# Opening row statistics in one run, 28 unread matmuls before the first rows, and two tiles' maxima before each step's first guess

**Trace summary.** One profiled execution on the slowest core, in us unless ns is written; L12 is line 12 of the kernel. 1 busy time (PEld: TensorE's weight loads), 2 busy tenths in 40 slices (PEclk: granted clock), 3 DMA queues, 4 the chain that ended last, 5 costly groups with the idle time before them and its releaser, 6 DMA issues.

```text
span 2908.7 us, 41204 instructions
## 1 busy us (share of the span) xinstructions
PE 2717.8 (93%) x11912; PEld 2006.5 (69%) x11912; DVE 2195.6 (75%) x5114; ACT 1731.4 (60%) x3180; POOL 125.5 (4%) x170
## 2 busy tenths in 40 slices
PE   4599999999999489999999999999998999999998
PEld 3377777777777256656566666666666888888886
DVE  4477777777777588889888988888984387776673
ACT  2678878878874767777777777687753411111110
POOL 0000000000000001100001010101011000000000
PEclk9799999999999699999999999999999999999999
DMA  1021111121121101111101011111111022222220
GB/s 51 30 72 50 61 62 49 56 67 49 52 69 40 60 26 39 41 39 41 52 28 53 29 51 38 41 38 41 38 42 64 24 76 77 78 98 76 76 78 29
DMA packets 40464, 151.17 MB, mean 52 GB/s; under 512 B 5921, under 2 KB 19680, under 8 KB 40032
## 3 DMA queue, kind: packets, MB, share of 16 engines
q1 hardware_dynamic: 40288, 149.53, 14.8%
HBM read 142.70 MB, written 3.41 MB: 50 GB/s over the span
## 4 chain that ended last, share of the span: by engine, by line
DVE 36%; PE 32%; DVEq 16%; issue 12%; ACT 2%; ACTq 1%; DMA 1%; POOLq 0%; POOL 0%; SPq 0%
PE bank_l L649 10%; PE bank_t L644 10%; DVE cand L1024 6%; DVE tops L1259 6%; DVE a_buf L1015 6%; DVEq L971 5%; DVE a_buf L1091 4%; PE bank_s L516 4%; PE bank_xa L470 3%; DVEq L1226 2%; DVEq L1213 2%; DVE ranked L1031 1%; DVE col_part L1234 1%; DVEq L1236 1%; DVEq L1035 1%
## 5 line engine op out<-in xcount | busy, mean ns | idle before, releaser
L516 PE MATMUL bank_s<-fb,ring 128*128 128x512 f32 x1352 | 619.9, 594 | 0.0
L516 PEld LDWEIGHTS bank_s<-fb,ring 128*128 128x128 f32 x1352 | 252.5, 190 | 244.5 <-issue 234.9
L470 PE MATMUL bank_xa<-xs,tr 128*128 128x256 f32 x1352 | 325.7, 382 | 10.5 <-ACT tr L662 10.5
L516 PE MATMUL bank_s<-xs,ring 128*128 128x257 f32 x1352 | 326.0, 379 | 0.0
L470 PE MATMUL bank_xa<-xa,tr 128*128 128x256 f32 x1352 | 321.1, 379 | 0.0
L470 PEld LDWEIGHTS bank_xa<-xa,tr 128*128 128x128 f32 x1352 | 251.8, 189 | 86.7 <-issue 55.2
L644 PE MATMUL bank_t<-fb,e 128*128 128x258 f32 x1352 | 299.0, 380 | 1.3 <-ACT fb L662 1.3
L649 PE MATMUL bank_l<-xa,kq 128*128 128x257 f32 x1352 | 297.9, 379 | 2.1 <-DVE kq L1362 2.1
L470 PEld LDWEIGHTS bank_xa<-xs,tr 128*128 128x128 f32 x1352 | 247.6, 189 | 60.8 <-ACT tr L662 29.7
L900 ACT ACTIVATE a_buf<-a_buf 128x3328 f32<-128x3328 f32 x26 | 77.4, 2977 | 356.3 <-DVE a_buf L1355 356.3
L649 PEld LDWEIGHTS bank_l<-xa,kq 128*128 128x128 f32 x1352 | 255.9, 189 | 40.1 <-DVE kq L1362 2.5
(11 more groups left out here) (216 smaller groups left out, 4005.6 us busy)
## 6 DMA issues: line engine op xcount, KB each, us to landing
ring<-in_adj_t SPq DMA_DIRECT2D x104, 832.0 KB, 4.6
e<-in_adj_t SPq DMA_DIRECT2D x52, 832.0 KB, 5.7
fb<-in_x SPq DMA_DIRECT2D x1, 3328.0 KB, 11.4
q_st<-kq SPq DMA_DIRECT2D x104, 32.0 KB, 3.2
kq<-in_x SPq DMA_DIRECT2D x26, 128.0 KB, 4.3
out<-stage SPq DMA_DIRECT2D x25, 128.0 KB, 1.7
kq<-in_u_all SPq DMA_DIRECT2D x1, 1536.0 KB, 6.4
ring<-in_rows SPq DMA_DIRECT2D x1, 384.0 KB, 3.5
```

What stands on the lines that cost most here:

```text
L470: last = mm(o, tr[par][:, b * P:(b + 1) * P], other, start=start, stop=stop)
L516: last = mm(bank_s[:, 0:width], ring[:, half, b * P:(b + 1) * P], src[:, j * row:j * row + width], start=(j == 0), stop=(j == NT - 1))
```

**Timings so far.**

- median of 3 runs: 2904.17 us (2900.19 to 2913.87)
- profiled execution: 2910.52 us, span 2908.7 us
- busy in the span: TensorE 93%, VectorE 75%, ScalarE 60%, GpSimd 4%
- x lands: 12.75 us from the span's start
- first transposes on TensorE: 36.50 us
- first logits of step 0, of step 1: 84.8 us, 941.2 us
- time of one tile, step 0, step 1: about 31.3 us, about 42.4 us

**Computes.**

```python
h = relu(layernorm(x))                      # x is 3327 x 256
x = x + L0(h, adj, ...)
h = relu(layernorm(x))
x = x + L1(h, adj, ...)

# L0: two steps, each on all rows
for s in range(2):
    logits = (Xa @ W1) @ W2 @ (Xa @ W3).T   # 3327 x 3327
    A = softmax of the largest logits of each row, that hold 0.9 of its softmax mass
    Xf = Rf @ Xf                            # adjacency, rows normalised
    Xb = Rb @ Xb
    Xa = A @ Xa
    Z = Z + (Xf @ U1[s] + Xb @ U2[s] + Xa @ U3[s])
return layernorm(X + Z) * gamma + beta
```

**Change tried.**

- x is loaded in two transfers, each with its own semaphore. VectorE runs 26 bn_stats back to back into one buffer, with one drain, then 26 bn_aggr, without the loop and the copies.
- TensorE runs 28 products of the identity with itself into bank_s, which nobody reads, after the small weight product and before the first transpose.
- At the start of each step all eight chunks of tile 1's logits are made and copied ahead of tile 0's guess, and VectorE takes the maxima of tile 0 and tile 1 one after the other; iteration 0 no longer does it. tops becomes two buffers, and top8 and cum8 (used only in a rare search) share memory with ranked.

```diff
--- before.py
+++ after.py
@@ -39,6 +39,7 @@
 EXACT_ROUNDS = 4
 FILL = ((1, 3, 4, 4, 4, 4, 2), (3, 3, 3, 3, 3, 3, 3, 2))
 SLACK = 4e-6
+WARM = 28
 
 
 FIRST = ((0.264, 2.558, -2.683), (0.143, 2.265, -2.499))
@@ -99,7 +100,7 @@
         w2_sb = e_buf[1][0:DA, D:D + DA]
         q_st = [sb(f"q_st{i}", [P, P]) for i in range(2)]
         shifts = [sb(f"shifts{i}", [P, 2]) for i in range(2)]
-        tops = sb("tops", [P, 8])
+        tops = [sb(f"tops{i}", [P, 8]) for i in range(2)]
         e_tops = [sb(f"e_tops{i}", [P, 8]) for i in range(2)]
         top_mass = [sb(f"top_mass{i}", [P, 1]) for i in range(2)]
         z = [sb(f"z{i}", [P, 1]) for i in range(2)]
@@ -150,8 +151,7 @@
         over = sb("over", [P, 1])
         n_tau = sb("n_tau", [P, 2])
         above = sb("above", [P, 1])
-        top8 = sb("top8", [P, 8])
-        cum8 = sb("cum8", [P, 8])
+        top8, cum8 = ranked[:, 0:8], ranked_cum[:, 0:8]
         tau = sb("tau", [P, 1])
         kept = sb("kept", [P, 1])
         bad = sb("bad", [P, 2])
@@ -171,6 +171,7 @@
         gb_sb = sb("gb_sb", [P, 2])
 
         x0 = fb[:, 0:NT * D]
+        x_stats = a_buf[:, 0:6 * NT]
         g_rows = fb[:, 0:NT * W]
         slb = fb[:, NT * W:NT * W + NP]
         hh = xa
@@ -199,7 +200,7 @@
         l_banks = (*bank_l, bank_t[0])
         chunk_bank = [bank_t[1], *l_banks, bank_t[1], *bank_l, bank_t[1]]
 
-        x_in = sem("x_in")
+        x_in = [sem(f"x_in{i}") for i in range(2)]
         w_in = sem("w_in")
         wqk_in = sem("wqk_in")
         u_in = sem("u_in")
@@ -269,6 +270,9 @@
             wide = P - (NP - N) if c == NL - 1 else P
             return bank[:, 0:n * wide].rearrange("p (t n) -> p t n", n=wide)
 
+        def first(k):
+            return isinstance(k, int) and k == 0
+
         def chunk_of(step, k):
             return chunk_base(step) + (8 if step == 0 else 10) * k
 
@@ -300,7 +304,9 @@
 
             for from_one in (kq_ready, xa_ready, a_ready, y_ready, x1_ready, hh_ready, hh_ready, sl_ready):
                 sp.sem_inc(from_one, 1)
-            sp.dma_start(x0, x).then_inc(x_in, 16)
+            for half in range(2):
+                part = slice(half * HALF * D, (half + 1) * HALF * D)
+                sp.dma_start(x0[:, part], x[:, part]).then_inc(x_in[half], 16)
             sp.dma_start(beta[1], rows[:, D + P:2 * D]).then_inc(ln_in, 16)
             sp.dma_start(w1t_sb, w1t).then_inc(w_in, 16)
             sp.dma_start(w2_sb, w2).then_inc(w_in, 16)
@@ -452,6 +458,8 @@
             last.then_inc(w12_done, 1)
             pe.wait_ge(w12_ready, 1)
             pe.wait_ge(wqk_in, 64)
+            for _ in range(WARM):
+                mm(bank_s[:, 0:P], ident[:, :], ident[:, :], start=True, stop=True)
 
             def transpose_blocks(bank, blocks):
 
@@ -588,7 +596,7 @@
                         if real(k + 2):
                             logits(step, k + 2, par, range(4))
 
-                    if real(k + 1):
+                    if real(k + 1) and not first(k):
                         logits(step, k + 1, 1 - par, range(4, NL))
                     if real(k - 2):
                         if step == 0:
@@ -604,7 +612,7 @@
                         pass
 
                 logits(step, 0, 0, range(NL))
-                logits(step, 1, 1, range(4))
+                logits(step, 1, 1, range(NL))
                 if step == 1:
                     pe.wait_ge(xb_ready, 1)
                 tiles(pe, iteration)
@@ -710,7 +718,7 @@
                 act.wait_ge(max_ready, step * NT + k + 1)
                 nc.scalar.activation(junk_act[:, 0:N], e_buf[par][:, 0:N], ACT.Exp, scale=0.5,
                                      bias=shifts[par][:, 1:2], accum_out=z_half[:, :])
-                nc.scalar.activation(e_tops[par][:, :], tops[:, :], ACT.Exp, bias=shifts[par][:, 0:1],
+                nc.scalar.activation(e_tops[par][:, :], tops[par][:, :], ACT.Exp, bias=shifts[par][:, 0:1],
                                      accum_out=top_mass[par][:, :])
 
             def whole_sum(par):
@@ -865,6 +873,7 @@
                         y_norm(k - 2)
 
                 copy_logits(step, 0, 0, range(NL))
+                copy_logits(step, 1, 1, range(NL))
                 for part in guess_parts(step, 0, 0):
                     part()
                 if step == 1:
@@ -923,16 +932,6 @@
             V.memset(signs[:, 1:2], 1.0)
             V.tensor_scalar(real_row[:, :], ident[:, P - 1:P], -1.0, 1.0, ALU.mult, ALU.add)
 
-            def pair_stats(src, pr):
-
-                for u in range(2):
-                    V.bn_stats(bst[u][:, :], src(2 * pr + u))
-                dve.drain()
-                for u in range(2):
-                    V.bn_aggr(mv[:, 2 * u:2 * u + 2], bst[u][:, :])
-                dve.drain()
-                V.tensor_copy(mvs[:, bass.ds(4 * pr, 4)], mv[:, :])
-
             def copy_rows(first, h_first, keep_rows):
 
                 with dve.Fori(0, PAIRS) as pr:
@@ -958,9 +957,13 @@
                 V.scalar_tensor_tensor(out=shift[:, :], in0=both[:, :, 0], scalar=-1.0, in1=rstd[:, :],
                                        op0=ALU.mult, op1=ALU.mult).then_inc(rstd_ready, 1)
 
-            dve.wait_ge(x_in, 16)
-            with dve.Fori(0, PAIRS) as pr:
-                pair_stats(lambda k: x0[:, bass.ds(k * D, D)], pr)
+            for k in range(NT):
+                if k % HALF == 0:
+                    dve.wait_ge(x_in[k // HALF], 16)
+                V.bn_stats(x_stats[:, 6 * k:6 * k + 6], x0[:, k * D:(k + 1) * D])
+            dve.drain()
+            for k in range(NT):
+                V.bn_aggr(mvs[:, 2 * k:2 * k + 2], x_stats[:, 6 * k:6 * k + 6])
             norms(1)
             copy_rows(0, 0, True)
 
@@ -1110,22 +1113,22 @@
                 V.scalar_tensor_tensor(out=a_buf[:, :], in0=e[:, :], scalar=hi[:, :], in1=e[:, :],
                                        op0=ALU.is_lt, op1=ALU.mult, accum_out=mass[:, :])
                 dve.drain()
-                V.max(top8[:, :], a_buf[:, :])
+                V.max(top8, a_buf[:, :])
                 V.tensor_scalar(above[:, :], mass[:, :], -1.0, z[par][:, :], ALU.mult, ALU.add)
                 dve.drain()
 
                 V.tensor_tensor(above[:, :], above[:, :], tgt[:, 1:2], ALU.min)
                 dve.drain()
 
-                V.tensor_tensor_scan(cum8[:, :], top8[:, :], top8[:, :], above[:, :], ALU.add, ALU.max)
-                dve.drain()
-                V.tensor_tensor(cum8[:, :], cum8[:, :], top8[:, :], ALU.subtract)
-                dve.drain()
-                V.tensor_scalar(cum8[:, :], cum8[:, :], tgt[:, 0:1], 4.0, ALU.is_ge, ALU.mult)
-                dve.drain()
-                V.tensor_tensor(cum8[:, :], cum8[:, :], top8[:, :], ALU.add)
-                dve.drain()
-                V.tensor_reduce(tau[:, :], cum8[:, :], AX, ALU.min)
+                V.tensor_tensor_scan(cum8, top8, top8, above[:, :], ALU.add, ALU.max)
+                dve.drain()
+                V.tensor_tensor(cum8, cum8, top8, ALU.subtract)
+                dve.drain()
+                V.tensor_scalar(cum8, cum8, tgt[:, 0:1], 4.0, ALU.is_ge, ALU.mult)
+                dve.drain()
+                V.tensor_tensor(cum8, cum8, top8, ALU.add)
+                dve.drain()
+                V.tensor_reduce(tau[:, :], cum8, AX, ALU.min)
                 dve.drain()
                 V.scalar_tensor_tensor(out=a_buf[:, :], in0=e[:, :], scalar=tau[:, :], in1=e[:, :],
                                        op0=ALU.is_ge, op1=ALU.mult, accum_out=kept[:, :])
@@ -1254,11 +1257,11 @@
 
             def row_max(step, k, par):
                 dve.wait_ge(l_copied, NL * (step * NT + k) + NL)
-                V.memset(tops[:, :], 0.0)
-                dve.drain()
-                V.max(tops[:, :], e_buf[par][:, 0:N])
-                dve.drain()
-                V.tensor_scalar(shifts[par][:, :], minus[:, :], tops[:, 0:1], None, ALU.mult).then_inc(max_ready, 1)
+                V.memset(tops[par][:, :], 0.0)
+                dve.drain()
+                V.max(tops[par][:, :], e_buf[par][:, 0:N])
+                dve.drain()
+                V.tensor_scalar(shifts[par][:, :], minus[:, :], tops[par][:, 0:1], None, ALU.mult).then_inc(max_ready, 1)
 
             def add_self(step, k):
 
@@ -1322,7 +1325,8 @@
 
                 if step == 1:
                     scale_xb()
-                row_max(step, 0, 0)
+                for u in range(2):
+                    row_max(step, u, u)
                 tiles(dve, iteration)
```

**After the run.** Faster: a run takes 1.2% less time than it did.

| | before | after |
|---|---|---|
| median | 2902.2 us (2900.19 to 2913.87, 4 runs) | 2872.81 us (2868.5 to 2878.11, 4 runs) |
| span of the profiled execution | 2908.7 us | 2870.2 us |

The ratio is 0.9883, 95% interval 0.9849 to 0.9918: 24 to 44 us less. The kernel before scatters more than the other. In two later sets beside the experiments its median was 2912.33 us (14 runs) and 2911.32 us (17 runs). Its times lie in two groups, about 2899 to 2904 us and 2907 to 2918 us: three of the four runs here are in the lower group, 11 of the 31 later ones. Its profiled execution (2910.52 us) is in the upper group, so the two traces differ by 38.5 us where the medians of this table differ by 29.

What follows compares the result with a forecast made beforehand. The prediction saw three places where one engine waits for a serial chain: opening statistics 12, projection 9 and start of each step 5.5 sum to 26.5 us less, rounded to 27, so 2877 us; range 2864 to 2892.

Steps and rivals of the forecast that it cites:

- The statistics: Opening, VectorE: 26 statistics back to back, x in halves, end near 21 us, not 34.52; 9 to 14 us less, 12 summed.
- The projection of keys and queries: TensorE, 26 tiles: 28 products raise the clock, tile about 1.25 us, not 1.72; 12 us if it stays (60%), 9 taken.
- The start of step 0: Tile 1's copies delay the guess about 4 us, but masking then follows at once: 5.5 us less.
- The start of step 1: The 4 us are paid and only the 3.63 us maximum with its small operations leaves the path: no gain.

**Why the prediction was right, and what it missed.**

The prediction was 2877 us, range 2864 to 2892; measured were 2872.81 us, 29 us less than the kernel before beside it (2902.2 us) and 39 us less than in two later, larger sets of the kernel before (2912.33 and 2911.32 us). That 27 us forecast and 29 us measured lie so close is in part luck. The base of 2904.17 us came from three runs, two of them in the lower of the two groups in which the times of the kernel before lie. With the 2911 to 2912 us of the larger sets as the base, the same 27 us would have given 2884 to 2885 us, still in the range but 12 us too slow. Each term of the sum was smaller than what its place gave. The main cause is the opening: the first logits of step 0 come at 58.40 us instead of 84.82, 26.4 us of the 38.5 us between the two profiled executions. Of these 13.6 us come from the faster statistics and 12.8 us from the higher clock of TensorE. 6.0 us come from the start of step 0, and some 7 us, which the prediction didn't have, from step 1, where VectorE stalls at fewer places.

**The statistics (12 us in the sum).** Right in mechanism and size. 26 statistics took 8.59 us (forecast 9.8) and the aggregations 1.82 (forecast 3); the first half of x had landed by 7.93 us (forecast 8). The end of the statistics moved from 34.52 to 18.91 us, 15.6 us, more than the 9 to 14 named; 2 us of it were lost because the 28 unread products held TensorE until 23.07 us while the first rows were ready near 20.6. What reached the path was 13.6 us. With 19 products instead of 28 the first transposes came 2.3 us earlier and the clock was up all the same.

**The projection of keys and queries (9 us, taken from 12 us if the clock stays up, with a chance of 60%).** The reading was right: four matmul records took 1.19 us there and 0.71 us elsewhere, so the stage ran at the lower clock, although the clock column read 1.00. With the old loop of statistics the same stretch, 36 to 82 us, shows the same durations and a granted clock of 0.50. With the products the stage takes 35.5 us instead of 48.3, 12.8 us less. Without the products, and all else of the change in place, it takes 48.3 us again, the first logits come 10.7 us later and the kernel takes 2885.17 us, 12.4 us more than the kernel after. The clock stayed up in the kernel after, but 60% was not too careful: with x in one transfer the stage started at the higher clock, lost it at about 28 us, had 0.50 from there to 50 us and regained it at about 52 us. The Trainium skill, "TensorE: Matmul & The Clock Gate", Part 1, "What's actually happening", says that "the default state is throttled, and activity releases the throttle"; the traces agree with both halves: of the 28 products' records 16 fell in the 3.5 us from 14.5 us and 34 in the 3.5 us from 19.0 us, and where 13.10 us of waiting followed the products, the granted clock of the stage was 0.50.

**Statistics and products need each other.** The prediction added their gains as two terms. With the old loop of statistics, and all else of the change in place, the clock fell in the 13.10 us wait and the first logits came at 84.11 us, 0.7 us ahead of the kernel before. That kernel took 2906.76 us, a ratio of 0.9984 (0.9964 to 1.0004) to before; its gain of some 5 us at the start of step 0 was lost again in step 1. So the products gained nothing when the rows came 13 us after they ended. The faster statistics gain without the products: first logits at 69.13 us, 15.7 us ahead of the kernel before.

**The start of step 0 (5.5 us).** Right. The maximum of tile 1 left VectorE's path between guess and masking, and tile 1's copies delayed the guess by 3 us (forecast 4). With the old starts of both steps put back the masking of tile 0 came 6.6 us later, 0.6 of it from the opening, and the kernel took 2878.66 us, 5.9 us more than the kernel after.

**The start of step 1 (no gain).** Right. The lead over the kernel before is 32.2 us where step 0 ends and 32.6 us at the first attention product of step 1. TensorE did 23 us of adjacency product earlier and then idled until the masked row came, since VectorE's cut of the first tile ended the wait, not TensorE's backlog.

**The missed step: that nothing changes once the steps are running.** The sum ended with the starts; 32 us were in the trace by then, and 38.5 us at the end. The step that failed is the silent one that loops with unchanged code keep their length. In step 1 one turn of the loop, two tiles, fell from 95.1 us to 94.4 on average over four turns. VectorE stands at the loop's first instruction for 2.8 us in each turn, in both kernels, and beside it at three places before (0.41, 0.32 and 0.26 us) and at one after (0.44 us), with the same instructions. The kernel before with 39 unread memsets of VectorE added in its first idle time, which moves its loop to the place that it has after the change, showed the single place and 377.6 us for four turns instead of 380.5. From the end of step 0 to tile 24 of step 1 it took 1230.0 us instead of 1236.3, and its time had a ratio of 0.9972 (0.9954 to 0.9989), of which in the profiled execution a late rise of the clock in the projection stage is a part. Short falls of TensorE's clock are part of the 7 us as well: three in step 1 of the kernel before, none after. In the sum 9 us stood for 12.8, 12 for 13.6, 5.5 for 6.0 and nothing for the 7 us in step 1. These runs show that the place in the program decides where VectorE stalls, not by what mechanism. The profiles count 152 DMA packets of the kind "instruction" in the two kernels with three such places and 143 or 144 in the six with one, which points to the loading of instructions. The Trainium skill, "Runtime: NRT & Kernel Launch", "Instruction fetch mechanics", says that a branch whose target is outside the instructions on hand must fetch them first, "an ifetch stall"; the 2.8 us at the loop's first instruction, once in each turn and with two such packets around it, agree with that, but no run here separates a fetch from another cause.

**What to carry to other kernels.**

Judge the clock of a stage by the length of a matmul shape that also stands elsewhere in the trace (1.19 us against 0.71), not by the busy share or by a clock column of 1.00 near the start; a stage with TensorE 92% busy ran at half clock for 46 us. Unread products paid here only when they ended as the real work began: fit their number to the wait (19 did what 28 did, and 2 to 3 us sooner, with little margin), and shorten the wait first. A stage of such short matmuls with small waits can lose the clock or regain it on its way, so compare traces and not one time. When the lead over the kernel before grows in a loop that was not edited, look at the "issue" waits of the engine with the longest chain, since 39 instructions more ahead of the loop were worth some 0.7 us in each turn here, short falls of the clock included.

**What the runs showed of the hardware.**

- The granted clock in the windows view stood at 1.00 in the opening of the kernel before and of the kernel without products, while durations said half clock. It stood at 0.50 for the same stage in the kernel with the old loop of statistics, whose trace had a change of the clock before it.
- The clock at half persisted through a stage of 46 us with TensorE 92% busy, and the same stage kept the full clock for 32 us and more once it had it, in three kernels (the kernel after, the one with 19 products, the one with the old step starts). Neither level always lasts: with x in one transfer the full clock was lost in the second tile and came back 24 us later, and in the kernel before with its program moved it rose some 25 us into the stage, at about 61 us.
- The same 56 records of products took 8.15, 8.50, 9.35 and 9.41 us in four kernels. They came 0.21 us apart before the clock rose and 0.11 us apart after it; the rise was at about 17.9 us in the first of these kernels and at about 20.7 us in the last.
- VectorE's stalls of 0.24 to 0.46 us in straight code sit at other instructions when its program is longer or shorter ahead of the loop: three places before, one with 39 instructions more, three others with the old loop of statistics. From the end of step 0 to tile 24 of step 1 that goes with 1236.3, 1230.0 and 1244.4 us, short falls of TensorE's clock included. The count of "instruction" DMA packets goes with it: 152, 144 and 152.
